# Turning all activations on the tensor engine instead of by transposing transfers, and running the second tile's gates beside the first down projection

### What is the reference?

```python
# layer 1: x is (4096, 1024) for each core, n has 256 states, f has 2736
v  = layernorm(x)
u  = rmsnorm(v, ssm_norm_w)
h  = scan(h * sigmoid(log_lambda) + u @ B_w.T)        # along the tokens
y  = v + h @ C_w.T + D_skip * u
z  = rmsnorm(y, ffn_norm_w)
x  = x + y + (silu(z @ w1.T) * (z @ w3.T)) @ w2.T
# layer 2: 1024 -> 4096 -> 1024, both "bitlinear"
v  = layernorm(x)
h  = gelu(bitlinear(v, w1, b1))
x  = x + v + bitlinear(h, w2, b2)
# bitlinear(x, w, b): xq = round(127 * rmsnorm(x) / rowmax), wq = ternary(w) by mean |w|
#                     (scaled xq) @ (scaled wq).T + b
```

### What does the change do?

No transfer transposes any more. TensorE turns u, z, the layer 2 input and the hidden row by matmuls with an identity into PSUM (eight of 128 columns for each 128 x 1024 part), and ScalarE or VectorE copies the result to UT, ZT, XQT or HQT. In layer 2 the turns take PSUM from the second output buffer, so that `dn` has one instead of two, and HQT is one buffer instead of two. The gates of tile 1 run ahead of and between parts of the down projection of tile 0; tile 2's preparation runs between the quarters of tile 1's down projection. The counting and ternary passes over layer 2's weights move one tile later.

```diff
+        def turn(dst, src, done):
+            for c in range(NC):
+                mm = e.transpose(dst[:, c * 128:(c + 1) * 128], src[:, c * 128:(c + 1) * 128],
+                                 IDB[:])
+            mm.then_inc(done, 1)
...
-        def turn_u(t, b):
-            q.wait_ge(a_u, 2 * t + b + 1)
-            q.wait_ge(p_bu, t)
-            e.dma_start_transpose(out=UT[:, :, b * 128:(b + 1) * 128], in_=R[b][:]).then_inc(d_ut, 16)
-        def turn_hq(i):
-            q.wait_ge(v_hq, i + 1)
-            if i >= 2:
-                q.wait_ge(p_m7, 2 * (i - 1))
-            e.dma_start_transpose(out=HQT[i % 2][:], in_=HQ[:]).then_inc(d_hqt, 16)
...
+        def copy_u(t, b):
+            q.wait_ge(p_tu, 2 * t + b + 1)
+            q.wait_ge(p_bu, t)
+            e.activation(out=UT[:, :, b * 128:(b + 1) * 128], in_=chunks(turned_u(t, b)),
+                         func=AF.Copy).then_inc(a_ut, 1)
...
+        for fs in range(NF):
+            gate_val(0, fs)
+            if fs in (1, 2):
+                turn_u(1, fs - 1)
+            if fs == 4:
+                bu(1)
+            if fs in (7, 8):
+                y(1, fs - 7)
+            if fs in (12, 13):
+                turn_z(1, fs - 12)
+
+        for g, d in (((0, 6), (0, 6)), ((6, 9), (6, 12)), ((9, 12), (12, 17)), ((12, 15), (17, 22))):
+            for fs in range(*g):
+                gate_val(1, fs)
+            for fs in range(*d):
+                down_0(fs)
+        for fs in range(15, NF):
+            gate_val(1, fs)
+        down(1, 0, 0)
+        for b in range(2):
+            turn_u(2, b)
+        down(1, 0, 1)
+        bu(2)
+        down(1, 1, 0)
+        for b in range(2):
+            y(2, b)
+        down(1, 1, 1)
+        for b in range(2):
+            turn_z(2, b)
+        for t in range(2, NT):
             last = t + 1 == NT
             for fs in range(NF):
                 gate_val(t, fs)
...
+                if not last and fs == 10:
+                    turn_u(t + 1, 0)
+                if not last and fs == 13:
+                    turn_u(t + 1, 1)
                 if not last and fs == 15:
                     bu(t + 1)
                 if not last and fs in (18, 19):
                     y(t + 1, fs - 18)
...
+            for h in range(2):
+                down(t, 0, h)
+            if not last:
                 for b in range(2):
-                    down(t, b)
...
+                    turn_z(t + 1, b)
+            down(t, 1, 0)
+            if last:
+                turn_x(0)
+            down(t, 1, 1)
...
+    TURN_X = {(i, 2 if i == 1 else 5): i + 1 for i in range(NB - 1)}
+    TURN_H = {(i, g): g for i in range(2, NB) for g in range(4)}
+    TURN_H.update({(1, 4 + g): g for g in range(4)})
...
         def up(i):
-            q.wait_ge(d_xqt[i % 3], 16 * (i // 3 + 1))
             for g in range(8):
...
                 mm.then_inc(p_m6, 1)
+                if (i, g) in TURN_H:
+                    turn_h(i - 1, TURN_H[i, g])
+                if (i, g) in TURN_X:
+                    turn_x(i + 1)
+
+        def turn_h(i, k):
+            q.wait_ge(v_hq, i + 1)
...
+            turn(PST[k % 2], HQ[:, k * 1024:(k + 1) * 1024], p_th2)
...
+        def copy_h(i, k):
+            q.wait_ge(p_th2, 4 * i + k + 1)
+            e.tensor_copy(out=HQT[:, 8 * k:8 * (k + 1), :], in_=chunks(PST[k % 2])).then_inc(v_ht, 1)
```

More of the change, by code:

```diff
@@ L154, in build @@
     ONES = TQ[0]
+    BWS = w2sb[:, 0:4, :].rearrange("p c n -> p (c n)").bitcast(F32).rearrange(
+        "p (c n) -> p c n", c=NC)
+    GV1 = [TQ[fs // 4][:].bitcast(BF16)[:, (fs % 4) * TT:(fs % 4 + 1) * TT] for fs in range(16)]
     SUMS = TO[0][:].bitcast(F32)
-    IDB = TM[:].bitcast(BF16)[:, 0:128]
     s1.close()
@@ L163, in build @@
     B2T = sbA(s2, "B2T", [128, D], F32)
-    XQT = [sbA(s2, "XQT%d" % i, [128, NC, 128], BF16) for i in range(3)]
+    XR = [sbA(s2, "XR%d" % i, [128, D], BF16) for i in range(3)]
+    XQT = [sbA(s2, "XQT%d" % i, [128, NC, 128], BF16) for i in range(2)]
     PRE = [sbA(s2, "PRE%d" % i, [128, 512], F32) for i in range(3)]
@@ L184, in build @@
     psO = [psA("psO%d" % i, [128, D]) for i in range(2)]
-    psT = [psG[b][:].bitcast(BF16) for b in range(2)]
+    inG = [psG[b][:].bitcast(BF16) for b in range(2)]
+    inO = [psO[b][:, 0:512].bitcast(BF16) for b in range(2)]
+    PST = [psO[0][:, h * 512:(h + 1) * 512].bitcast(BF16) for h in range(2)]
+    PS7 = [psO[1][:, h * 512:(h + 1) * 512] for h in range(2)]
     PS6 = [psG[0], psG[1], psG[2], psBU]
@@ L232, in build @@
     d_b = sem("d_b")
-    d_xqt = [sem("d_xqt%d" % i) for i in range(3)]
+    d_xr = [sem("d_xr%d" % i) for i in range(3)]
     d_x2 = [sem("d_x2%d" % i) for i in range(3)]
-    d_hqt = sem("d_hqt")
     d_out = [sem("d_out%d" % i) for i in range(3)]
@@ L244, in build, with gvs, turned_u, turned_z @@
     slot = lambda t, b: 2 * (t % 2) + b
-    P1 = {t: range(32 * (t - 1), 32 * t) for t in range(1, 5)}
-    P2 = {t: range(13 * (t - 5), min(13 * (t - 4), NPC)) for t in range(5, 15)}
+    P1 = {t: range(32 * (t - 2), 32 * (t - 1)) for t in range(2, 6)}
+    P2 = {t: range(11 + 13 * (t - 7), 11 + 13 * (t - 6)) for t in range(7, 16)}
+    P2[6] = range(0, 11)
     P2_FIRST = min(P2)
     TERN = (2, 6, 9, 14, 15, 17)
+    SKIP = ((P2_FIRST, 2), (P2_FIRST, 6))
+    TURN_X = {(i, 2 if i == 1 else 5): i + 1 for i in range(NB - 1)}
+    TURN_H = {(i, g): g for i in range(2, NB) for g in range(4)}
+    TURN_H.update({(1, 4 + g): g for g in range(4)})
+    COPY_H = {at: k for at, k in TURN_H.items() if k % 2 == 0}
+    def gvs(t, fs):
+        fsz = FSL[fs][1]
+        return GV1[fs][0:fsz, :] if t == 1 and fs < 16 else GV[0:fsz, fs, :]
+    def turned_u(t, b):
+        return inG[b] if t in (0, 2) else inO[b]
+    def turned_z(t, b):
+        return inO[b] if t == 1 else inG[b]
+    def ps_y(t, b, h):
+        if (t, b) == (2, 1):
+            return psBU[:] if h else psG[2][:]
+        return psO[b][:, h * 512:(h + 1) * 512]
+    def chunks(ap):
+        return ap.rearrange("p (c t) -> p c t", c=NC)
     def piece(ap, i):
@@ L304, in sync_prog @@
             load_x(1, b)
-        for t in range(NT):
+        for t in range(1, NT):
             for b in range(2):
-                if t:
-                    store_xo(t - 1, b)
-                if t and t + 1 < NT:
+                store_xo(t - 1, b)
+                if t + 1 < NT:
                     load_x(t + 1, b)
             for b in range(2):
-                if t:
-                    store_xq(t - 1, b)
+                store_xq(t - 1, b)
             if t == NT - 1:
                 q.wait_ge(p_val, NG * NT)
-                q.wait_ge(d_ts[0], 16 * (NPC // 2))
-                q.wait_ge(d_ts[1], 16 * (NPC // 2))
-                turn_xq(0)
+                q.wait_ge(d_ts[0], 16 * (NPC // 4))
+                q.wait_ge(d_ts[1], 16 * (NPC // 4))
+                for i in range(3):
+                    load_xr(i)
                 e.dma_start(out=B1T[:], in_=brow(b1d, F2)).then_inc(d_b, 16)
@@ L345, in store_out @@
             e.dma_start(out=rows(out, i), in_=XO[i % 3][:]).then_inc(d_out[i % 3], 16)
-        turn_xq(1)
         for b in range(2):
             store_xo(NT - 1, b)
+        for i in range(2):
+            q.wait_ge(d_ts[i], 16 * (NPC // 2))
         for g in range(4):
@@ L354, in sync_prog @@
         q.wait_ge(p_o, NB)
-        turn_xq(2)
         for i in range(2):
@@ L480, in pieces @@
                     nxt[0] += 1
+        for b in range(2):
+            stats_e(0, b)
+        for b in range(2):
+            scale_e(0, b)
+        for b in range(2):
+            stats_a(2, b)
+        for b in range(2):
+            stats_z(2, b)
+        stats_e(1, 0)
         nxt = [0]
-        for t in range(NT):
+        for t in range(2, NT):
             last = t + 1 == NT
             for fs in range(NF):
-                if t and fs == 0:
+                if fs == 0:
                     stats_e(t - 1, 1)
-                if t and fs == 1:
+                if fs == 1:
                     scale_e(t - 1, 0)
-                if t and fs == 5:
+                if t == P2_FIRST and fs == 2:
+                    for i in range(NTQ):
+                        load_2(i)
+                if fs == 5:
                     scale_e(t - 1, 1)
@@ L499, in pool_prog @@
                     stats_z(t + 1, 1)
-                if fs in TERN:
+                if fs in TERN and (t, fs) not in SKIP:
                     pieces(t, 1)
-            pieces(t, 3)
+            pieces(t, 7 if last else 3)
             stats_e(t, 0)
             pieces(t, 4)
-            if t + 1 == P2_FIRST:
-                for i in range(NTQ):
-                    load_2(i)
         scale_e(NT - 1, 0)
@@ L625, in act_prog @@
         for b in range(2):
[L626 to L629, removed]
+            copy_z(0, b)
+        for fs in range(NF):
+            if fs == NF - 1:
+                copy_z(1, 0)
+            silu(0, fs)
+            if fs in (0, 1):
```

(214 more changed lines are left out.)

152 lines of the change are left out of this document (80 added, 72 removed).

### What does the profiler show before the change?

The page is one execution under the profiler, slowest core; times in us unless marked ns, Lnnn a source line. Parts: engine busy times, 40 slices in busy tenths (PEclk is TensorE's granted clock), DMA queues, the critical chain, the costliest instruction groups (busy, mean ns, idle before and its releaser), DMA issues.

```text
span 2041.1 us, 34615 instructions; the slowest of 8 cores (2027.5 to 2041.1 us)
## 1 busy us (share of the span) xinstructions
PE 1897.9 (93%) x11426; PEld 1114.8 (55%) x11426; DVE 1212.6 (59%) x1881; ACT 682.2 (33%) x1534; POOL 483.2 (24%) x915
## 2 busy tenths in 40 slices
PE   2549999989999999999999799999999999999998
PEld 1437666756677666766667344444444444444443
DVE  3225545557777777777773645655555565555563
ACT  2104555532222222222222423444333344433342
POOL 2001211133444444444430211110111111111110
PEclk9879999989999999999999999999999999999999
DMA  9965777674445444454432943334433334443322
GB/s 199 172 109 135 194 174 185 166 168 118 110 117 150 124 127 111 118 149 128 125 99 69 261 104 74 74 87 94 93 93 83 73 78 93 93 93 93 75 68 65
DMA packets 301617, 242.12 MB, mean 119 GB/s; under 512 B 238848, under 2 KB 252160, under 8 KB 300032
## 3 DMA queue, kind: packets, MB, share of 16 engines
q1 hardware_dynamic: 266816, 146.83, 30.1%
q0 software_dynamic: 16192, 59.52, 12.3%
q10 hardware_dynamic: 18432, 33.56, 6.1%
HBM read 149.43 MB, written 50.33 MB: 98 GB/s over the span
## 4 chain that ended last, share of the span: by engine, by line
PE 59%; DMA 14%; DVE 8%; issue 6%; POOL 6%; SPq 3%; ACT 2%; another core or an unknown queue 2%; DVEq 0%; ACTq 0%; POOLq 0%
PE psO L829 21%; PE psG L814 15%; PE psG L728 12%; PE psBU L814 5%; DMA UT<-R 2%; DMA TQ<-f1T 2%; PE psO L741 2%; DMA f1h<-TO 2%; DMA w<-w13T 2%; PE psBU L689 2%; PE psO L701 1%; DMA f2h<-TO 1%; DVE SM L934 1%; DVE X L925 1%
## 5 line engine op out<-in xcount | busy, mean ns | idle before, releaser
L728 PE MATMUL psG<-ZT,w 128*128 128x256 bf16 x5376 | 615.7, 275 | 27.7 <-DVE GV L917 21.1
L728 PEld LDWEIGHTS psG<-ZT,w 128*128 128x128 bf16 x5376 | 524.0, 99 | 118.2 <-issue 48.0
L829 PE MATMUL psO<-f2q,HQT 128*128 128x512 fp8e4 x2048 | 451.4, 381 | 9.1 <-DMA HQT<-HQ 9.1
L814 PE MATMUL psG<-f1q,XQT 128*128 128x512 fp8e4 x1536 | 344.0, 380 | 6.0 <-DVE PRE L1066 5.8
L829 PEld LDWEIGHTS psO<-f2q,HQT 128*128 128x128 bf16 x2048 | 201.4, 98 | 254.1 <-issue 15.5
L662 ACT ACTIVATE H<-PRE 128x512 f16<-128x512 f32 x256 | 160.9, 629 | 483.9 <-DVE PRE L1066 482.3
L741 PE MATMUL psO<-w2sb,GV 128*128 128x512 bf16 (+1 forms) x1320 | 298.3, 380 | 0.0
L917 DVE TENSOR_TENSOR GV<-GS,psG 128x256 bf16<-128x256 bf16 x352 | 146.1, 416 | 228.7 <-ACT GS L592 225.0
L592 ACT ACTIVATE GS<-psG 128x256 bf16<-128x256 f32 x352 | 132.8, 380 | 433.4 <-PE psG L728 425.7
L814 PEld LDWEIGHTS psG<-f1q,XQT 128*128 128x128 bf16 x1536 | 150.2, 98 | 189.4 <-issue 10.4
L741 PEld LDWEIGHTS psO<-w2sb,GV 128*128 128x128 bf16 (+1 forms) x1320 | 125.3, 98 | 170.2 <-issue 35.6
(11 more groups left out here) (87 smaller groups left out, 1445.9 us busy)
## 6 DMA issues: line engine op xcount, KB each, us to landing
X<-x SPq DMA_DIRECT2D x32, 512.0 KB, 4.9
TQ<-f1T ACTq DMA_DIRECT2D x64, 256.0 KB, 4.0
xoh<-X SPq DMA_DIRECT2D x32, 512.0 KB, 4.9
TQ<-f2T ACTq DMA_DIRECT2D x64, 256.0 KB, 4.1
TQ<-f1T POOLq DMA_DIRECT2D x64, 256.0 KB, 3.7
TQ<-f2T POOLq DMA_DIRECT2D x64, 256.0 KB, 3.5
XO<-xoh SPq DMA_DIRECT2D x32, 512.0 KB, 3.3
out<-XO SPq DMA_DIRECT2D x32, 512.0 KB, 3.2
```

Source lines behind the costliest of these rows:

```text
L728: mm = e.matmul(psG[n % 3][0:fsz, k * TT:(k + 1) * TT], w13[:, at:at + fsz], ZT[:, c, :], start=(c == 0), stop=(c == NC - 1))
L814: mm = e.matmul(PS6[n % 4][:], XQT[i % 3][:, c, :], f1q[:, c, g * 512:(g + 1) * 512], start=(c == 0), stop=(c == NC - 1))
L829: mm = e.matmul(psO[i % 2][:, h * 512:(h + 1) * 512], HQT[i % 2][:, fc, :], f2q[:, fc, h * 512:(h + 1) * 512], start=(fc == 0), stop=(fc = ...
```

### What were the times without the change?

| what | value |
|---|---|
| time, median of 3 runs | 2046.53 us (2044.01 to 2048.99) |
| the profiled execution's own time | 2042.63 us |
| its span, on the slowest core | 2041.1 us |
| TensorE busy (matmul) | 1897.9 us, 93% of the span |
| VectorE, ScalarE, GpSimd busy | 59%, 33%, 24% |
| longest total of TensorE waits | 50.8 us for the transfers that fill UT, the longest single one 40.5 us |
| TensorE waits for the transfers that fill HQT | 9.1 us, 2 times |
| span of each of the 8 cores | 2027.5 to 2041.1 us, clock 0.978 to 0.985 |

### What was predicted before the run?

It took TensorE as the bound where most of the change acts. Its terms, 82 + 31 - 8 - 40 - 10 + 18 + 13, summed to 86 us more, so 2133 us, range 2098 to 2172.

### Faster or slower?

The edit cost 3.0% of the run time.

The changed kernel takes 2108.35 us (median), against 2047.76 us for the kernel before: a ratio of 1.0295, with a 95% interval from 1.0273 to 1.0318. It is 60.6 us slower. (In one of its four runs, of 2242.02 us, four cores ran at a lower granted clock, 0.92 instead of 0.98; that run is counted in the median, which is 2106.72 without it, but not in the ratio.)

What follows compares the result with a forecast made beforehand.

Steps and rivals of the forecast that it cites:

- Layer 2's turns: Layer 2: 40 transposes in each of 32 blocks, 0.51 us per eight, add 82 us of TensorE time.
- the turns would not wait for the hidden row: Layer 2: the hidden row is written by 1517.3 us, before the next up projection begins at 1521.7.
- Layer 1's turns: Layer 1: 32 transposes for each of 15 tiles add 31 us, of which perhaps 8 us fill TensorE gaps.
- The start: First tiles: removing the 40.5 us wait for the second tile's turned input gains 40 us; some 18 us are given back.
- a serial chain: Third tile: statistics, turn, scan, norm have only quarters of a down projection to hide behind; some 18 us given back.
- The change of layers and the last block: Between the layers and at the end: the change of layers and the last block's unhidden turns cost about 13 us.
- The case for a faster kernel: Transposes at 53 ns or less, mostly hidden behind weight loads and gaps, 50 us saved at the start: near 2035 us; faster 0.04.

### Why was the prediction right, and where its terms were off?

The prediction said slower, 2133 us with a range from 2098 to 2172; measured were 2108.35. The main cause is the one forecast: in the middle of layer 2 TensorE has no idle time (busy 700.00 of 700 us, before and after), so five turns of eight transposes lengthen each block by their full 2.23 us, from 27.62 to 29.86, and layer 2 from its first hidden down projection by 64.4 us. With the transposing transfers and their buffers put back in layer 2 alone, and layer 1 as changed, the kernel took 2043.52 us: 0.40% less than the kernel before, where the full change took 2.95% more, and that part of layer 2 took what it took before. With seven of eight layer-2 transposes left out, but every copy, wait and buffer kept, 40 us of the loss went away; it was not all of it because the short turns then waited for a copy.

Term by term:

- **Layer 2's turns, forecast 82 us.** Right in kind, too large in size. The 0.51 us for eight was half of a record of 1.01 us, taken to be at half clock. The halving was sound: the granted clock reads 1.00 around that record, but in the changed kernel turns of the same length, as the one at 172.05 us, stand at a granted clock of 0.50. The error is that a record holds the end of the last transpose, which overlaps what follows. From start to start eight cost 0.445 us, so 160 turns cost 71 us. In the stretch from the first hidden down projection lie 153 of them, 68.1 us. That it grew by 64.4 is because the first and the last hidden down projection of the kernel before took 2.4 and 1.7 us longer than now: they ran at a granted clock of 0.85 and 0.89, right behind waits of 6.7 and 2.4 us for the transfer that fills HQT. That the turns would not wait for the hidden row held in the middle of layer 2.
- **Layer 1's turns, forecast 31 us, with 8 filled into gaps and 10 of waits removed.** From the third tile to the last gates 52 turns cost 23.1 us and the stretch grew by 5.9: 17.2 us did not show, against the 18 forecast. So apart from the price of a turn the sum held; how it divides is less sure. The 8.7 us of waits for the transfers that filled UT went, a wait of 7.2 us for the weight thresholds fell to 0.5, and waits for VectorE's products fell from 20.2 to 14.9; new waits of 7.2 us for the normalized u came. With seven of eight of these transposes left out the kernel got about 7 us shorter instead of 20, with intervals that overlap, which points to more than 8 us hidden.
- **The start, forecast 40 us gained and 18 given back.** Gained were 25.6 us, with some 4 us of the second and third tiles' turns already paid; the forecast with them is 18. The wait of 40.5 us is gone; the transfers behind it had taken 54.9 us to land (median of two) while the DMA engines were 99% busy, against 5.2 us for the next two of the same kind. At the third tile TensorE now waits 7.6 and 2.4 us for its input u and 1.1, 1.2 and 0.9 us for z, 13 us in all, in the place where the forecast put the cost of a serial chain. No run changed the start alone, so its share of the time is read from the profiles only.
- **The change of layers and the last block, forecast 13 us lost.** 19.4 us were lost at the change of layers (20.2 - 0.8); before the last block's down projection its unhidden turns made a gap of 4.5 us instead of 2.5, and 1.7 of these 2 us came back with the down projection itself, which now runs at full clock. For the change of layers the forecast named no cause, so that it came near is luck. The larger part is 13.8 us in which TensorE waits in the middle of the last down projection, because the ternary pieces, moved one tile later, stand in VectorE's program before the residual addition that frees the PSUM of the first layer-2 turn. With those pieces done between the gates instead, the wait was gone and the kernel took 13 us less by the ratios.

The sum was 86 us; 64.1 were measured in the profiles and 60.6 in the medians. The largest single error is the price of a transpose: at 0.445 instead of 0.51 us the 220 new turns cost 98 us instead of 113. The other 7 us are the errors of the remaining terms: the start came out better by about 7 and the two hidden down projections by 4, the change of layers worse by some 3.

The case for a faster kernel needed most transposes to hide behind weight loads and gaps. In the middle of layer 2 none did. The Trainium skill advises ("VectorE: DVE Perf Modes", Rules for kernel authors) to transpose 128x128 on TensorE where PSUM is acceptable as the destination, and on the transfer crossbar otherwise. By the measurements here, where TensorE is full and the transfers run beside it, it is the other way round: a block with transfers took 27.62 us, the time of its 128 matmuls of 216 ns, and the turns added 2.24.

### What carries over to other kernels?

In the stretch where TensorE was busy 100%, each transpose given to it cost its start-to-start time, 55.6 ns, and the same work done by transfers beside it had cost nothing; look for stretches where the engine waits anyway before giving it more. This change was worth 0.4% in layer 1 (turns, start and moved pieces together, which no run separates) and cost 3.35% in layer 2, so such a change is best split by stage and each stage judged by its own waits. When background work is moved later, look at what stands behind it in the same engine's program: here seven small pieces, five of which waited for stores, held the tensor engine for 13.8 us.

### What did the runs show that was not expected?

- In layer 2 the record of a single transpose is 219 ns long (median), that of a group of eight 0.61 us, yet the next matmul starts 0.445 us after the group's start. For a short instruction the length of its record is a poor price; the distance between starts is the price. The Trainium skill ("TensorE: Matmul & The Clock Gate", Part 4: PE-mode transpose) gives about 390 ns for a 128x128 bf16 transpose in isolation and about 275 ns in one kernel. The records here are shorter than both, and in this stream the transposes followed each other at 55.6 ns, at a granted clock of 1.00.
- A copy of a turned 128 x 1024 part out of PSUM took 0.68 us on VectorE and 1.00 us on ScalarE, and neither held TensorE in the middle of layer 2.
- From its first to its last hidden down matmul layer 2 is the same on all cores to within 3 us, layer 1 is not: with layer 2's turns cut to an eighth, the last gate matmul began at 1080.5 us on one core and at 1103.2 us on another in the same execution. So a gain of a few us in layer 1 can't be read from one core's profile; it needs the ratio of runs.
